# Two graph layers: ten of fifty tiles gather 15 chunks of edges, and the surplus is taken in two revisits of the next tile's chunks

## The diff under test

Ten tiles (1, 6, ..., 46) have windows of 1920 edges and 15 gathers, the others 2048 edges and 16. The surplus may now be up to 256 edges: it lies in the next window's first two chunks, and PE revisits both, the first before its visit to chunk 0 and the second before its visit to chunk 1. Chunks 0 and 1 are both split, and chunk 2 takes the place of chunk 1 among the whole ones. The buffers of `high` and `low` are dealt out in a ring over all split chunks. The copy of the transposed sums and the second product of each tile move one place later in the period. Its core:

```diff
-CH = MAIN + 1
+CH = MAIN + 2
-VIS = MAIN + 1
+AGAIN = 2
+SHORT = tuple(range(1, 47, 5))
-WHOLE = (1, 4, 7, 9, TAIL)
+WHOLE = (2, 4, 7, 9)
...
+def mains(t):
+    return MAIN - 1 if t in SHORT else MAIN
...
-C_CNT, C_RCP, C_AGG, C_AGGT, C_AGGC, C_MEAN = 3, 3, 5, 5, 7, (9, 10, 11, 12)
+C_CNT, C_RCP, C_AGG, C_AGGT, C_AGGC, C_MEAN = 3, 3, 5, 5, 8, (10, 11, 12, 13)
...
-                    for c in range(0 if n else MAIN, MAIN):
+                    for c in range(0 if n else MAIN, mains(t)):
...
                         if c in SPLIT:
-                            wait(pool, s_low, (n - 1) * NS + SPLIT.index(c) + 1)
+                            wait(pool, s_low, lowered(previous(n, c), c))
...
-                def revisit(t, k):
+                def revisit(t, k, c):
                     n = t + L * T
-                    pe.wait_ge(s_low, (n + 1) * NS + 1)
+                    h, b, last = mains(t) + c, slot(n + 1, c), c == AGAIN - 1
+                    pe.wait_ge(s_low, lowered(n + 1, c))
                     if L == 0:
-                        pe.matmul(psC[0:PN, k, 0:2], hot[:, TAIL, 0:PN], ones2[:, :], start=False, stop=True)
-                    pe.matmul(psA[0:PN, k, :], hot[:, TAIL, 0:PN], high[:, 0, :], start=False, stop=False)
-                    pe.matmul(psA[0:PN, k, :], hot[:, TAIL, 0:PN], low[:, 0, :], start=False,
-                              stop=True).then_inc(s_used, 1)
+                        pe.matmul(psC[0:PN, k, 0:2], hot[:, h, 0:PN], ones2[:, :], start=False, stop=last)
+                    pe.matmul(psA[0:PN, k, :], hot[:, h, 0:PN], high[:, b, :], start=False, stop=False)
+                    m = pe.matmul(psA[0:PN, k, :], hot[:, h, 0:PN], low[:, b, :], start=False, stop=last)
+                    if last:
+                        m.then_inc(s_done, 1)
...
                 def period(t, k, j, jp, chunks, dense, norms):
-                    if chunks and dense:
-                        revisit(t - 1, 1 - k)
-                    for c in range(MAIN):
+                    for c in range(places(t)):
                         if chunks:
+                            if dense and c < AGAIN:
+                                revisit(t - 1, 1 - k, c)
                             visit(t, k, c)
```

More of the change, by code:

```diff
@@ L19 @@
+import itertools
 from contextlib import ExitStack
@@ L43 @@
 KC = D // 128
-WHOLE = (1, 4, 7, 9, TAIL)
-SPLIT = tuple(c for c in range(CH) if c not in WHOLE)
-NS = len(SPLIT)
+WHOLE = (2, 4, 7, 9)
+SPLIT = tuple(c for c in range(MAIN) if c not in WHOLE)
 PARTS = 8
@@ L70, with tile_of, visited, lowered @@
 C_ALL = C_ONE + 128
+def mains(t):
+    return MAIN - 1 if t in SHORT else MAIN
+COL = tuple(itertools.accumulate((mains(t) for t in range(NT)), initial=0))
+def tile_of(n):
+    return n % NT
+USED0 = tuple(itertools.accumulate((mains(tile_of(n)) for n in range(2 * NT)), initial=0))
+LOW0 = tuple(itertools.accumulate((sum(c < mains(tile_of(n)) for c in SPLIT) for n in range(2 * NT)), initial=0))
+SPLITS = tuple((n, c) for n in range(2 * NT) for c in SPLIT if c < mains(tile_of(n)))
+def visited(n, c):
+    return USED0[n] + c + 1 if n >= 0 else 0
+def lowered(n, c):
+    return LOW0[n] + SPLIT.index(c) + 1 if n >= 0 else 0
+def slot(n, c):
+    return (lowered(n, c) - 1) % PARTS
+def slot_used(n, c):
+    before = lowered(n, c) - 1 - PARTS
+    return visited(*SPLITS[before]) if before >= 0 else 0
+def fetched(n, c):
+    return 16 * sum(c < mains(tile_of(m)) for m in range(n + 1))
+def previous(n, c):
+    return max((m for m in range(n) if c < mains(tile_of(m))), default=-1)
+def revisited(n):
+    return n - n // NT if n > 0 else 0
 def constants(np):
@@ L86, in constants @@
     c[:, C_EPS2] = EPS * EPS
-    c[:, C_STEP:C_STEP + NT + 1] = SPAN * np.arange(NT + 1)
+    c[:, C_STEP:C_STEP + NT + 1] = 128 * np.array(COL)
     return c
@@ L107 @@
 TAIL_AT, TAIL_VISIT = 9, 13
-C_CNT, C_RCP, C_AGG, C_AGGT, C_AGGC, C_MEAN = 3, 3, 5, 5, 7, (9, 10, 11, 12)
+C_CNT, C_RCP, C_AGG, C_AGGT, C_AGGC, C_MEAN = 3, 3, 5, 5, 8, (10, 11, 12, 13)
+LAST_AGGC = 7
 C_XR2 = 7
+EXT_AT = 13
 C_HB, C_DEV0, C_HG, C_HA, C_U, C_DEV1, C_SHIFT, C_KEEP, C_Z = 1, 3, 4, 5, 7, 9, 10, 11, 12
@@ L117, in over_periods, with places @@
         period(t, t % 2, t // 2, (t - 1) // 2, t < NT, 1 <= t <= NT, t >= 2)
+def places(t):
+    return mains(t) if t < NT else MAIN
 def is_last(t):
@@ L132, in is_second @@
     return isinstance(t, int) and t == 1
[L135 to L140, removed]
 def build(nc, x, xcol, src, dst, edges, wT, vecs, cols, consts, out, z1, sums):
@@ L199, in build @@
         spare = sb("spare", [125, 2 * LAG], I32)
-        ends = sb("ends", [128, (NT + 2) * MAIN, 2], I32)
+        ends = sb("ends", [128, COL[NT] + AGAIN, 2], I32)
         key = sb("key", [128, 2, CH])
@@ L252, in build @@
         s_row = [sem(f"s_row{c}") for c in range(CH)]
-        s_used, s_desc, s_iota = sem("s_used"), sem("s_desc"), sem("s_iota")
+        s_used, s_done, s_desc, s_iota = sem("s_used"), sem("s_done"), sem("s_desc"), sem("s_iota")
         s_high, s_low = sem("s_high"), sem("s_low")
@@ L279, in window @@
             def window(t, k, at):
[L280 to L283, removed]
+                sp.dma_start(ends[:, COL[t]:COL[t] + AGAIN, :],
+                             edges[bass.ds(at, AGAIN * 128), :].rearrange("(c p) e -> p c e", c=AGAIN)).then_inc(s_win[k], 16)
+                if t < NT:
+                    count = mains(t) - AGAIN
+                    sp.dma_start(ends[:, COL[t] + AGAIN:COL[t + 1], :],
+                                 edges[bass.ds(at + AGAIN * 128, count * 128), :].rearrange("(p c) e -> p c e", c=count)).then_inc(s_win[k], 16)
             window(0, 0, 0)
@@ L304, in load_weights @@
             def load_weights(L):
-                sp.wait_ge(s_used, 1 if L == 0 else VIS + 1)
+                sp.wait_ge(s_used, 1 if L == 0 else visited(1, 0))
                 sp.dma_start(w[:, L, :, :, :].rearrange("p s c d -> p (s c d)"),
@@ L328, in tile @@
                 def tile(t, k, j):
-                    if L == 0:
+                    if L == 0 and t + 2 <= NT:
                         load_window(t + 2, k, j + 1)
@@ L379, in _ @@
                 sp.wait_ge(s_st[k], 2 * STORED)
-                sp.wait_ge(s_win[k], 32 * (NT // 2 + 1))
+                sp.wait_ge(s_win[k], 32 * (NT // 2) + (16 if k == 0 else 0))
         @block.gpsimd
@@ L387, in gather @@
             def gather(L, t, c):
-                column = t * MAIN + c
+                column = COL[NT] if c == TAIL else COL[t] + c
                 ahead = L == 1 and t == 0
@@ L433, in _ @@
                         pool.wait_ge(s_win[t % 2], 32 * (t // 2 + 1))
-                    for c in range(0 if n else MAIN, MAIN):
+                    for c in range(0 if n else MAIN, mains(t)):
                         if t == NT - 1 and c == TAIL_AT:
-                            pool.wait_ge(s_win[0], 32 * (NT // 2 + 1))
+                            pool.wait_ge(s_win[0], 32 * (NT // 2) + 16)
                             with pool.If(tail):
@@ L439, in _ @@
                         if c in SPLIT:
-                            wait(pool, s_low, (n - 1) * NS + SPLIT.index(c) + 1)
+                            wait(pool, s_low, lowered(previous(n, c), c))
                         else:
-                            wait(pool, s_used, (n - 1) * VIS + c + 1)
+                            wait(pool, s_used, visited(previous(n, c), c))
                         gather(L, t, c)
@@ L475, in _ @@
                         pe.matmul(psA[0:125, 0, :], same[:, :], grow[:, 0:D], start=True, stop=True).then_inc(s_gs, 1)
+                    pe.wait_ge(s_gnew, GT * (L + 1))
                 def adjacency(c):
@@ L490, in visit @@
                     if c in SPLIT:
-                        pe.wait_ge(s_low, n * NS + SPLIT.index(c) + 1)
+                        pe.wait_ge(s_low, lowered(n, c))
                     else:
-                        pe.wait_ge(s_row[c], 16 * (n + 1))
+                        pe.wait_ge(s_row[c], fetched(n, c))
                     if is_last(t) and c == TAIL_VISIT:
@@ L507, in visit @@
                     first, last = c == 0, is_last(t) and c == MAIN - 1
-                    if c == MAIN - 1:
+                    if c == EXT_AT:
                         with pe.If(flag):
@@ L518, in visit @@
                     if c in SPLIT:
-                        b = SPLIT.index(c) % PARTS
+                        b = slot(n, c)
                         pe.matmul(psA[0:PN, k, :], hot[:, c, 0:PN], high[:, b, :], start=first, stop=False)
                         pe.matmul(psA[0:PN, k, :], hot[:, c, 0:PN], low[:, b, :], start=False,
-                                  stop=last).then_inc(s_used, 2 if last else 1)
+                                  stop=last).then_inc(s_used, 1)
                     else:
@@ L628, in split @@
                 def split(t, k, c):
[L630 to L634, removed]
+                    n = t + L * T
```

(57 more changed lines are left out.)

## The computation

```python
# layer 0 (s, d = sources and destinations of the 100000 edges)
agg = segment_sum(x[s], d) / maximum(count(d), 1)
h = x @ w_self.T + agg @ w_neigh.T + bias
x = layernorm(x + relu(layernorm(h) * gamma + beta))
# layer 1
h = layernorm(x) * gamma + beta
mean = segment_sum(h[s], d) / maximum(count(d), 1)
out = layernorm(x + relu(mean @ W_l.T + b_l + h @ W_r.T) + x)
```

## Where the time went without the edit

| | before |
|---|---|
| time, median of 3 runs | 2044.95 us (2044.44 to 2045.89) |
| the profiled execution, its own time | 2046.42 us |
| its span | 2044.6 us |
| mean granted TensorE clock | 0.998 |
| PE busy | 1928.4 us (94%) |
| VectorE busy | 1402.5 us (69%) |
| ScalarE busy | 1143.3 us (56%) |
| GpSimd busy | 1520.7 us (74%) |
| gathers | 800 in layer 0, 784 recorded in layer 1 |

### Profiler output for the unedited kernel

The page is one execution under the profiler, slowest core; times in us unless marked ns, Lnnn a source line. Parts: engine busy times, 40 slices in busy tenths (PEclk is TensorE's granted clock), DMA queues, the critical chain, the costliest instruction groups (busy, mean ns, idle before and its releaser), DMA issues.

```text
span 2044.6 us, 25279 instructions
## 1 busy us (share of the span) xinstructions
PE 1928.4 (94%) x6507; PEld 1060.3 (52%) x6507; DVE 1402.5 (69%) x2956; ACT 1143.3 (56%) x2112; POOL 1520.7 (74%) x1616
## 2 busy tenths in 40 slices
PE   5999999999999999999999999999999999999998
PEld 4555555555555555555544444444444444444444
DVE  6777777777777777777766666666666666666665
ACT  2555555555555555555555555555555555555555
POOL 7777777777777777777677777777777777777774
PEclk9999999999999999999999999999999999999999
DMA  8888888888888888888777878788787878778784
GB/s 279 276 247 252 246 253 250 248 252 250 253 246 252 245 253 248 250 250 251 226 213 231 241 230 241 233 237 235 236 239 232 241 230 241 232 239 237 235 240 148
DMA packets 182344, 492.51 MB, mean 241 GB/s; under 512 B 47574, under 2 KB 54230, under 8 KB 181819
## 3 DMA queue, kind: packets, MB, share of 16 engines
q0 software_dynamic: 128080, 419.94, 69.8%
q1 hardware_dynamic: 54122, 70.91, 10.4%
HBM read 465.12 MB, written 25.60 MB: 240 GB/s over the span
## 4 chain that ended last, share of the span: by engine, by line
PE 45%; DVE 16%; DMA 14%; ACT 11%; issue 7%; POOL 3%; ACTq 1%; DVEq 0%; POOLq 0%; SPq 0%
PE psH L543 17%; DVE low L869 13%; ACT high L634 11%; PE psA L520 10%; PE psA L524 9%; DMA rows<-x,ends 7%; DMA rows<-z,ends 7%; PE psA L521 6%; POOL rows L390 3%; PE psX L592 1%; DVE hot L817 1%; DVE psH L922 1%; PE psC L517 1%; ACTq L633 1%; DMA z<-zo 0%
## 5 line engine op out<-in xcount | busy, mean ns | idle before, releaser
L869 DVE TENSOR_TENSOR low<-rows,high 128x512 fp32r<-128x512 f32 x1199 | 826.8, 690 | 605.1 <-ACT high L634 604.0
L634 ACT ACTIVATE high<-rows 128x512 fp32r<-128x512 f32 x1200 | 753.9, 630 | 768.9 <-DMA rows<-z,ends 376.1
L390 POOL DMA_INDIRECT rows<-x,ends x800 | 760.4, 951 | 247.3 <-DVE low L869 118.8
L390 POOL DMA_INDIRECT rows<-z,ends x784 | 743.2, 948 | 242.5 <-DVE low L869 120.9
L520 PE MATMUL psA<-high,hot 128*125 128x512 f32 x1200 | 635.7, 530 | 62.4 <-DVE low L869 51.4
L521 PE MATMUL psA<-low,hot 128*125 128x512 f32 x1200 | 474.1, 395 | 0.0
L524 PE MATMUL psA<-rows,hot 128*125 128x512 f32 x800 | 426.4, 615 | 0.0
L543 PE MATMUL psH<-w,xT 128*125 128x512 f32 x800 | 408.1, 591 | 0.0
L543 PE MATMUL psH<-w,aT 128*125 128x512 f32 x800 | 407.4, 592 | 0.0
L520 PEld LDWEIGHTS psA<-high,hot 128*125 128x125 f32 x1200 | 224.0, 187 | 347.8 <-issue 335.0
L517 PE MATMUL psC<-ones,hot 128*125 128x2 f32 x800 | 310.1, 388 | 16.7 <-DVE low L869 10.7
(11 more groups left out here) (110 smaller groups left out, 876.6 us busy)
## 6 DMA issues: line engine op xcount, KB each, us to landing
rows<-x,ends POOLq DMA_INDIRECT x800, 4.3
rows<-z,ends POOLq DMA_INDIRECT x784, 3.8
xT<-xcol SPq DMA_DIRECT2D x50, 250.0 KB, 5.1
xs<-x SPq DMA_DIRECT2D x50, 224.0 KB
z<-zo SPq DMA_DIRECT2D x50, 224.0 KB
xs<-z SPq DMA_DIRECT2D x50, 224.0 KB
out<-zo SPq DMA_DIRECT2D x50, 224.0 KB
w<-wT SPq DMA_DIRECT2D x2, 2048.0 KB, 13.0
```

What stands on the lines that cost most here:

```text
L390: pool.indirect_dma_start(rows[:, c, :], None, z1[0:LATE, :] if ahead else table[L], bass.IndirectOffsetOnAxis(ap=esrc[:, c:c + 1] if ahea ...
L634: act.activation(high[:, i % PARTS, :], rows[:, c, :], ACT.Copy).then_inc(s_high, 1)
L869: v.tensor_tensor(low[:, i % PARTS, :], rows[:, c, :], high[:, i % PARTS, :].bitcast(F32), ALU.subtract).then_inc(s_low, 1)
```

## A guess before measuring

The prediction took gather issue on GpSimd to pace both layers, with PE becoming layer 0's limit after the change. Layer 1's -12.5 us and layer 0's +10 us made -2.5 us, so 2042.5 us, between 2029 and 2053 us.

## On the chip

Change in run time: -0.88%.

| | before | after |
|---|---|---|
| time, median | 2045.31 us (4 runs, 2044.44 to 2045.89) | 2027.3 us (4 runs, 2025.49 to 2028.23) |
| ratio | | 0.9912 (95% interval 0.9899 to 0.9924) |
| span of the profiled execution | 2044.6 us | 2026.4 us |
| first to last gather, layer 0 | 1005.4 us, 800 gathers | 996.5 us, 791 gathers |
| first to last gather, layer 1 | 1004.6 us, 800 gathers | 994.3 us, 791 gathers |

The change made the kernel faster by 0.9%, 18 us, in both layers. The two lower rows come from the timeline of GpSimd, start of the first gather of a layer to start of its last. The first 16 gathers of layer 1 read their indices from `esrc` and not from `ends`, so the page lists them apart.

A forecast was written before the change was run, and what follows sets the result against it.

The forecast's parts named there:

- The gathers pace both layers at 1.25 us: GpSimd, both layers: issuing gathers sets the pace, 1.25 us each, 20.0 us a tile, although DMA share and PE's load differ.
- Each layer loses ten gathers, 12.5 us: GpSimd, both layers: one gather fewer in ten tiles saves at most 10 x 1.25 = 12.5 us a layer.
- PE has 0.35 us a tile to spare in layer 0: PE, layer 0: idle for 13.9 us in 40 tiles, nearly all for a chunk's low half; 17.5 us in fifty tiles.
- A pass costs 0.7 us: PE: each of 39 more passes a layer costs 0.58 us, or 0.82 where the count's matmul shows; taken as 0.7 us.
- layer 0 grows by 10 us: Layer 0: 27 us of added PE work meet 17.5 us of idle time, so PE becomes the limit; some 10 us longer.
- Layer 1 gives 12.5 us: Layer 1: PE's 1.35 us idle a tile takes in about 0.6 us more, so the full 12.5 us is saved.
- What stood beside the sum: Remark: if PE's busy time in layer 0 holds hidden waiting, both layers save and the time falls towards 2020 us.

## Review

### Why the prediction was wrong

The prediction was 2042.5 us, the measured time 2027.3 us. The main cause of the measured 18 us is that the issue of gathers on GpSimd, 1.25 us each, paces the kernel in both layers, before the change and after it, and that the change takes nine of them from each layer (18 x 1.25 = 22.5 us). With the short tiles taken out of the change and all of PE's added work left in, the kernel was 1.0011 times the kernel before; with nineteen short tiles instead of ten it went from 0.9912 to 0.9805.

- **The gathers pace both layers at 1.25 us: right.** The same pitch was measured after the change, 641 gathers in 800 us of layer 0 and 720 in 900 us of layer 1. Nine more gathers taken from each layer saved another 10 and 12.5 us.
- **Each layer loses ten gathers, 12.5 us: a little too much.** It was nine, 11.25 us. Windows of 1920 edges leave a surplus in the last tile, and the tail gather, which was not issued before, is now issued in each layer (791 records, where 790 were counted on).
- **PE has 0.35 us a tile to spare in layer 0: this is the step that failed.** It was taken from the busy sum, 800 - 786.06 us in 40 tiles. (Only 8.7 of those 13.9 us were waits for a chunk's low half, not nearly all.) The reserve was about 1.35 us a tile, 68 us in fifty tiles, and not 17.5. What PE needs for a tile is seen where it has fallen behind the gathers and nothing makes it wait. In the kernel before that is near the start, between the `high` of one revisit and the next:

```profile
61.38 0.47 PE L537 MATMUL psA<-high,hot 128*125 128x512 f32 x1
80.01 0.47 PE L537 MATMUL psA<-high,hot 128*125 128x512 f32 x1
```

  That is 18.63 us for the tile, against the 20.0 us of its gathers. With the second pass of the change a full tile took PE 19.2 us by the same reading, with a third pass added 19.8 us. The missing waits were inside the drawn matmuls: a matmul whose successor starts 0.31 us later is drawn as 0.47 us, so that a wait of 0.34 us between two chunks is not printed at all and one of about 0.35 us as 0.21. The chain of waits gave the true figure all the time. Its steps for a tile, 13 passes of 0.58, four whole visits of 0.96, eight products of 0.86 and 0.43 us of transposes, add up to 18.7 us.
- **A pass costs 0.7 us: too much, 0.57 us.** The chain's 0.34 + 0.24 us has the count's matmul in it already; in layer 1, which counts nothing, a pass costs 0.46 us. The 0.24 us that the chain shows for the count at one place came behind a wait and are no second cost.
- **So layer 0 grows by 10 us: wrong by both.** 39 passes of 0.57 us are 22 us and fit into 68 us of reserve. Layer 0 became shorter by 8.9 us. With the added revisit alone taken out again, the time was 0.9910 of before against 0.9912: its work costs nothing that the runs can show.
- **Layer 1 gives 12.5 us: nearly.** It gave 10.3 us, with nine gathers.
- **What stood beside the sum came true.** The prediction said that if PE's busy time held hidden waiting, both layers would save and the time would fall towards 2020 us. It stood as a remark that moved neither the sum nor the range, whose lower end was 2029 us.

PE was busy for 98.3% of the layer 0 stretch before (786.06 of 800 us), where a tile needed 18.63 of 20.0 us of it, or 93%. With three passes a tile it was busy for 99.96% (799.65 us), and the gathers still set the pace. The Trainium skill, page "Perfetto Trace Analysis", section "Identifying the Most-Contended Engine", warns that the busy share of matmuls is no good measure of how near PE is to its limit, and names MFU (the share of the peak rate of arithmetic that the kernel reaches) and the busy share of weight loads instead. The trace agrees in that: with three passes the number of PE's matmuls had grown by 9% (2842 to 3091) and the weight loads went from 56% (450.62 us) to 63% (500.95 us), while the busy share of matmuls had less than 2% left to grow. The page's reason is that pipelined instructions look smaller in the trace; here they look longer, 0.47 us for a matmul whose successor starts 0.31 us later.

Of the 22.5 us, 4.3 us were given back by the traces (spans 2044.6 and 2026.4 us). In layer 0 the gathers saved 8.9 instead of 11.25 us, and nearly all of the difference lies at the start of the kernel: the distances over 1.35 us between gathers, all of them in the first 100 us, hold 8.7 us beyond the pitch instead of 6.7. The largest of them is a wait for PE: the third place is now one that PE reads whole, and the gather of the second tile into it waits for PE's late first tile. The timeline of GpSimd before:

```profile
28.05 1.15 POOL L390 DMA_INDIRECT rows<-x,ends  x1 [1.25 <-PE psA L524]
...
32.37 1.18 POOL L390 DMA_INDIRECT rows<-x,ends  x1 [0.63 <-PE psA L524]
```

and after:

```profile
31.60 2.10 POOL L446 DMA_INDIRECT rows<-x,ends  x1 [3.68 <-PE psA L581]
```

3.68 us of waiting instead of 1.88. Layer 1 gave 10.3 of 11.25 us, with a somewhat longer wait at its second tile, and the stretch after the last gather grew from 24.5 to 25.6 us, while the first gather began 0.2 us earlier. That the wait comes from the order of the whole and split places was not tried. With no short tiles the same wait of 3.7 us stood in the trace; the gathers of its layer 0 took 1010.4 us, 5.0 us more than in the kernel before, of which 2.3 us are longer distances near the start and the rest a slower pitch of that execution (1.254 us in both layers), whose cause is open.

### What to carry to other kernels

When an engine is not the one that sets the pace, don't read its reserve from its busy time, above all for PE: add up the steps of one period from the chain of waits, or find a stretch where the engine has fallen behind and works without a wait, and take its period there from the starts in the timeline. Hold that against the period of the steady stage. To see what paces a steady stage, count the issues in two stages with different loads on the other engines; the count that keeps its pitch is the limit. And to measure a reserve outright, add known work to the suspected engine in one stage alone and watch the others too: here a stage that had got no work was longer by 2.8 us in the same execution, so that the 3.6 us of the stage with the work were for the most part not the work's.

### What the runs showed of the hardware that was not expected

- The gap of 0.3 us before each gather belongs to the pitch: 0.95 us of building and 0.30 us between, 1.25 us together, with empty buffers at the start as in the steady state, and with whatever semaphore named behind it. Whether the issue alone makes this pitch or the transfer has a share in it was not measured apart; the DMA share was 0.83 and 0.80 in the two layers at the same pitch.
- The pitch itself differed between executions of kernels of this kind, 1.250 or 1.253 to 1.254 us, nearly the same in the two layers of one execution; why was not found.
- The two-column matmul of the count is drawn as 0.17 to 0.57 us, and the chain of waits gives it 0.00 or 0.01 us when it is queued behind another. Neither is its cost. From one chunk's `low` to the next chunk's with nothing waited for, layer 0, which counts, takes 0.57 us (kernel before):

```profile
61.69 0.39 PE L538 MATMUL psA<-low,hot 128*125 128x512 f32 x1
62.26 0.39 PE L521 MATMUL psA<-low,hot 128*125 128x512 f32 x1
```

  and layer 1, which doesn't, 0.46 us (kernel after):

```profile
1497.06 0.40 PE L596 MATMUL psA<-low,hot 128*125 128x512 f32 x1
1497.52 0.39 PE L578 MATMUL psA<-low,hot 128*125 128x512 f32 x1
```

  So it costs 0.11 us, and the chain puts that into the `high` behind it, 0.34 instead of 0.23 us. Its mean drawn length in layer 0 rose from 387 to 448 ns as PE went from having a reserve of 7% to having almost none, though it did the same work.
